# Cross-attention and a routed feed-forward: two buffers of raw weights, the weights' steps spread over the batches, a new order on VectorE and ScalarE

**Trace summary.** The page is one execution under the profiler, slowest core; times in us unless marked ns, Lnnn a source line. Parts: engine busy times, 40 slices in busy tenths (PEclk is TensorE's granted clock), DMA queues, the critical chain, the costliest instruction groups (busy, mean ns, idle before and its releaser), DMA issues.

```text
span 768.5 us, 17661 instructions
## 1 busy us (share of the span) xinstructions
PE 670.2 (87%) x4806; PEld 463.5 (60%) x4807; DVE 439.6 (57%) x1399; ACT 464.6 (60%) x771; POOL 418.1 (54%) x571
## 2 busy tenths in 40 slices
PE   1698987998988889889879889998999999999991
PEld 1676775787766767668768635554555555555550
DVE  3348676777787578788777855445333333333330
ACT  6688886687877768877877533443444444444441
POOL 4323356456565554755665257676555655555552
PEclk9899999999999999999999989999999999999997
DMA  7416745444464354366351346566666666666563
GB/s 195 110 53 183 205 119 139 133 140 115 131 179 102 105 179 125 107 164 195 114 145 52 104 96 124 93 110 106 117 111 111 111 112 111 118 110 115 106 122 56
DMA packets 51362, 94.53 MB, mean 123 GB/s; under 512 B 17024, under 2 KB 25344, under 8 KB 51312
## 3 DMA queue, kind: packets, MB, share of 16 engines
q1 hardware_dynamic: 34096, 60.02, 28.0%
q0 software_dynamic: 16400, 33.89, 24.5%
q10 hardware_dynamic: 816, 0.02, 0.1%
HBM read 61.89 MB, written 32.01 MB: 122 GB/s over the span
## 4 chain that ended last, share of the span: by engine, by line
PE 33%; issue 14%; DMA 13%; DVE 11%; POOL 6%; ACT 5%; DVEq 1%; POOLq 1%; another core or an unknown queue 1%; ACTq 0%; SPq 0%
PE bank L1416 12%; DMA out_rows<-ctx_raw,meta 8%; PE bank L1425 6%; PE bank L1270 4%; PE bank L1258 3%; DMA ctx_raw<-xf_rows,meta 3%; DMA w_raw<-in_L_ffn_w 3%; PE bank L1394 2%; PE bank L1244 2%; ACT squares L609 1%; POOL exp_f L466 1%; DVE w L984 1%; PE bank L1405 1%; POOL ctx_max L479 1%; PE bank L1216 1%
## 5 line engine op out<-in xcount | busy, mean ns | idle before, releaser
L1416 PE MATMUL bank<-w,ctxT 128*128 x756 | 174.8, 381 | 0.9 <-DVE ctxT L1169 0.9
L555 POOL DMA_INDIRECT out_rows<-ctx_raw,meta x63 | 100.3, 1593 | 104.9 <-DMA out_rows<-ctx_raw,meta 90.1
L1270 PE MATMUL bank<-ctx_part,a_part 125*112 125x512 f16 x576 | 139.4, 388 | 9.6 <-DVE a_part L860 9.3
L1258 PE MATMUL bank<-xnT,ctxT 128*125 128x224 f16 x1152 | 128.5, 272 | 6.8 <-DVE xnT L881 4.8
L1258 PEld LDWEIGHTS bank<-xnT,ctxT 128*125 128x125 f16 x1152 | 119.6, 145 | 8.1 <-issue 6.7
L1416 PEld LDWEIGHTS bank<-w,ctxT 128*128 128x128 f16 x756 | 74.3, 98 | 77.0 <-issue 2.9
L650 ACT ACTIVATE ctxT<-bank 128x1000 f16<-128x1000 f16 x96 | 95.6, 1016 | 19.7 <-PE bank L1216 19.6
L1270 PEld LDWEIGHTS bank<-ctx_part,a_part 125*112 125x112 f16 x576 | 73.3, 132 | 51.2 <-DVE x L889 5.1
L803 ACT ACTIVATE ctxT<-bank,cols 128x256 f32<-128x256 f32 x63 | 29.9, 474 | 115.2 <-issue 97.1
L1425 PE MATMUL bank<-w2s,ctxT 128*128 x378 | 91.9, 379 | 2.4 <-DVE ctxT L1174 2.4
L543 POOL DMA_INDIRECT ctx_raw<-xf_rows,meta x66 | 66.9, 1014 | 20.2 <-issue 18.6
(11 more groups left out here) (161 smaller groups left out, 1067.1 us busy)
## 6 DMA issues: line engine op xcount, KB each, us to landing
ctx_raw<-in_ctx SPq DMA_DIRECT2D x48, 448.0 KB
w_raw<-in_L_ffn_w SPq DMA_DIRECT2D x23, 512.0 KB
x<-in_x SPq DMA_DIRECT2D x16, 448.0 KB, 5.6
out_rows<-x SPq DMA_DIRECT2D x16, 448.0 KB, 4.4
xf_rows<-xf SPq DMA_DIRECT2D x16, 448.0 KB
ctx_raw<-in_ctx SPq DMA_DIRECT2D x48, 52.0 KB
meta<-route_table SPq DMA_DIRECT2D x66, 1.0 KB
ctx_raw<-xf_rows,meta POOLq DMA_INDIRECT x66
```

What stands on the lines that cost most here:

```text
L555: g.indirect_dma_start(out=out, out_offset=bass.IndirectOffsetOnAxis(ap=meta[n][:, 0:1], axis=0), in_=y_sb[n % 2], in_offset=None, compute ...
L1258: ins = t_.matmul(dst, ctxT[u][:, hc * KD + k, c * CS:c * CS + CR], xnT[u][:, hx, k, :], start=j == 0, stop=j == KD * len(PARTS) - 1)
L1270: ins = t_.matmul(O_ps[t][0:TT, :], a_part[ha][:, c, t * TT:(t + 1) * TT], ctx_part[u][hc][:, c, :], start=c == 0 and (ha, hc) == PARTS[0] ...
L1416: ins = t_.matmul(H_ps[u][:, :], rows, w, start=m == 0, stop=m == KD * len(PARTS) - 1)
```

**Old kernel.**

| what | before |
|---|---|
| measured time, median of 3 | 763.14 us |
| the profiled execution: its time, and its span | 770.2 us, 768.5 us |
| busy in the span: TensorE, VectorE, ScalarE, GpSimd | 670.2, 439.6, 464.6, 418.1 us |
| TensorE busy in the stretch 0 to 20 us | 3.81 us, granted clock 1.00 |
| TensorE busy in the stretch 20 to 60 us | 31.75 us, granted clock 0.91 |
| TensorE busy in the stretch 60 to 100 us | 37.29 us, granted clock 1.00 |
| TensorE busy in the stretch 220 to 260 us | 33.86 us, granted clock 0.96 |
| TensorE busy in the stretch 340 to 380 us | 35.64 us, granted clock 1.00 |
| TensorE busy in the stretch 500 to 600 us (second phase) | 96.86 us, granted clock 1.00 |

**Task.**

```python
x = x + tanh(g_xattn[0]) * xattn(layernorm(x), ctx, ctx)     # x: (16, 224, 512), ctx: (16, 750, 512)
x = x + tanh(g_ffn[0]) * ffn(layernorm(x), gate_w, w1, w2, w3)

def xattn(x, w1, w2):                                        # one batch: its own context serves as both weights
    a = gelu(einsum('etd,ecd->etc', x, w1), approximate=True)
    return einsum('etc,ecd->etd', a, w2)

def ffn(x, gate_w, w1, w2, w3):                              # 8 experts, top 2; w1, w3: (8, 512, 256), w2: (8, 256, 512)
    xf = x.reshape(T, D)                                     # T = 3584 rows
    top_scores, top_idx = top_k(softmax(xf @ gate_w), 2)
    scale[t, top_idx[t]] = top_scores[t]                     # zero elsewhere
    xs = scale.T[:, :, None] * xf[None]
    h = silu(xs @ w1) * (xs @ w3)
    return (h @ w2).sum(axis=0)
```

**Modification.** There are two buffers for raw weights (w_raw) and two of each scale. In each batch one matrix goes through all its steps within the batch (own_matrix); in odd batches a second one is loaded and its squares are taken (split_begin), and its other steps follow in the next batch (split_end). The sum of a weight has a place of its own in bank 7. The squares of the context are written into the low part's buffer, so the buffer for squares goes. keep_running is left out. The loop over five pairs of batches is written out. On VectorE, route_pos moves from the end of a batch to the start of the next, route_top goes ahead of the splits of the normed rows, the second a_low comes later, and several pairs of small instructions become one with a broadcast. In the front, the first norm comes ahead of the first context split, its two transposes use two banks, and GpSimd's two numberings of blocks move behind the batches.

```diff
-        w_raw = sb("w_raw", [P, KD * HID])
+        w_raw = [sb(f"w_raw{u}", [P, KD * HID]) for u in range(2)]
...
-        ctx_tot, w_tot = T_ps[0][:, spare:spare + NQ], [t[:, spare + NQ:spare + NQ + 1] for t in T_ps]
+        ctx_tot, w_tot = T_ps[0][:, spare:spare + NQ], L_ps[:, 144:145]
...
+        def matrix(n):
+            return n, (n - 1) % 3 if n else 2, (n - 1) // 3 if n else E - 1
+        def own_matrix(body, i, u, h):
+            body(*matrix(3 * h + u))
+        def split_begin(body, i, u, h):
             if u:
-                body(h * 3 + 2, 1, h)
+                body(*matrix(3 * h + 2))
+        def split_end(body, i, u, h):
+            if not u and i >= 2:
+                body(*matrix(3 * h - 1))
...
             def load_weight(n, kind, e):
-                if later(n, 1):
-                    sp.wait_ge(w_split, n)
+                if later(n, 2):
+                    sp.wait_ge(w_split, n - 1)
...
-                second_matrix(load_weight, i, u, h)
-                if not u:
-                    first_matrix(load_weight, i + 1, 1 - u, h)
+                for n in ((3 * h + 3,) if u else (3 * h + 1, 3 * h + 2)):
+                    if n >= 2:
+                        load_weight(*matrix(n))
...
             # GpSimd, behind the batches
-            batches(pool, step, seq, POOL_STEPS)
+            batches(pool, step)
+            pool.wait_ge(small_made, B * 4 - 4)
+            g.iota(bidx[:, :], pattern=[[1, NBM]], ...)
+            g.iota(landed_at[:, :], pattern=[[16, NBM // 2 + 1], [0, 2]], ...)
...
             # ScalarE, the squares of the context
-                a.activation(squares[0:CR, :].rearrange("p (c d) -> p c d", c=2), ctx_raw[0:CR, 2 * q:2 * q + 2, :], ACT.Square,
+                if later(i, 2):
+                    act.wait_ge(attn_part, (i - 2) * NQ + q + 1)
+                a.activation(ctx_part[i % 2][1][:, 2 * q:2 * q + 2, :], ctx_raw[0:CR, 2 * q:2 * q + 2, :], ACT.Square,
                              accum_out=ctx_sum[0:CR, q:q + 1]).then_inc(ctx_sum_ready, 1)
...
             # ScalarE, step
-                late_matrix(late_tot_out, i, u, h)
-                ctx_high_part(i + 1, w, 0)
-                late_matrix(weight_high, i, u, h)
-                ctx_high_part(i + 1, w, 1)
-                gelu(i, u, 1)
+                else:
+                    ctx_tot_out(i + 1)
+                    ctx_high_part(i + 1, w, 0)
+                    ctx_high_part(i + 1, w, 1)
+                    gelu(i, u, 1)
+                split_end(weight_tot_out, i, u, h)
                 ctx_high_part(i + 1, w, 2)
+                own_matrix(weight_squares, i, u, h)
+                split_end(weight_high, i, u, h)
                 ctxT_out(i + 1, w, 0)
                 ctxT_out(i + 1, w, 1)
-                if u:
-                    first_matrix(weight_squares, i, u, h)
+                own_matrix(weight_tot_out, i, u, h)
+                gelu(i, u, 2)
                 if later(i, 1):
                     xfT_out(i * 4, 0)
-                gelu(i, u, 2)
+                own_matrix(weight_high, i, u, h)
+                split_begin(weight_squares, i, u, h)
...
             # VectorE, step
                     residual(j, w)
-                if not u and later(i, 1):
+                if later(i, 3):
+                    route_pos(i - 3, w, (i - 3) // 2)
+                if later(i, 1):
                     stats2(j)
                 a_low(i, u, 0)
-                late_matrix(weight_scale, i, u, h)
-                if u:
-                    stats2(j)
+                if not later(i, 1):
+                    a_low(i, u, 1)
                 context_low(i + 1, w, 0)
-                context_factors(i + 1, w)
+                if later(i, 1):
+                    context_factors(i + 1, w)
                 if later(i, 3):
                     route_scores(i - 3, w)
+                if later(i, 1):
+                    a_low(i, u, 1)
+                    norm2(j)
+                split_end(weight_scale, i, u, h)
                 context_low(i + 1, w, 1)
-                late_matrix(weight_low, i, u, h)
-                a_low(i, u, 1)
-                if later(i, 1):
-                    norm2(j)
                 stats1(i + 1, w, (h + u) * 16 + 16)
+                split_end(weight_low, i, u, h)
                 context_low(i + 1, w, 2)
+                own_matrix(weight_scale, i, u, h)
                 a_low(i, u, 2)
...
                 norm1(i + 1, w)
-                xnT_low(i + 1, i * 4 + 2, w, 0)
...
                 if later(i, 2):
                     route_top(i - 2)
+                xnT_low(i + 1, i * 4 + 2, w, 0)
+                own_matrix(weight_low, i, u, h)
                 xnT_low(i + 1, i * 4 + 3, w, 1)
-                if not u:
-                    first_matrix(weight_scale, i, u, h)
-                if later(i, 2):
-                    route_pos(i - 2, u, h - 1)
...
             # TensorE, step
-                ctx_total(i + 1)
-                late_matrix(late_total, i, u, h)
+                if later(i, 1):
+                    ctx_total(i + 1)
                 scores(i, u, 1)
...
+                split_end(weight_total, i, u, h)
                 attend(i, u, 0)
-                late_matrix(total_taken, i, u, h)
+                if not later(i, 1):
+                    ctx_total(1)
                 trans_ctx(i + 1, w, 0)
                 trans_ctx(i + 1, w, 1)
                 scores(i, u, 2)
+                own_matrix(weight_total, i, u, h)
...
                 trans_ctx(i + 1, w, 2)
-                if u:
-                    first_matrix(weight_total, i, u, h)
+                rows_norm1(i + 1, i * 4 + 2, 0)
                 trans_ctx(i + 1, w, 3)
-                rows_norm1(i + 1, i * 4 + 2, 0)
                 attend(i, u, 2, (0,))
                 rows_norm1(i + 1, i * 4 + 3, 1)
                 attend(i, u, 2, (1,))
                 trans_ctx(i + 1, w, 4)
-                if not u:
-                    first_matrix(weight_total, i, u, h)
                 trans_ctx(i + 1, w, 5)
-                if u:
-                    keep_running(i, w)
                 if later(i, 2):
                     rank(i - 2)
```

More of the change, by code:

```diff
@@ L189, in build @@
         bmap = sb("bmap", [1, 3, NBM], I32)
-        bidx, landed_at = sb("bidx", [1, NBM]), sb("landed_at", [1, NBM + 2])
-        cnt_mapped, mapped, m_base = sb("cnt_mapped", [1, E]), sb("mapped", [1, E + 1]), sb("m_base", [1, 1])
+        bidx, landed_at, mapped, m_base = (xn[0:1, 0, lo:lo + n] for lo, n in ((4 * NBM, NBM), (5 * NBM, NBM + 2), (6 * NBM + 2, E + 1), (6 * NBM + E + 3, 1)))
+        cnt_mapped = sb("cnt_mapped", [1, E])
         meta_all = sb("meta", [P, RING, 2], I32)
@@ L227, in build @@
         a_high, a_split, xn_high = sem("a_high"), sem("a_split"), sem("xn_high")
-        w_last_loaded = sem("w_last_loaded")
-        w_loaded, w_sum_ready, w_tot_made, w_gsum_ready, w_scaled = (sem(n) for n in ("w_loaded", "w_sum_ready", "w_tot_made", "w_gsum_ready", "w_scaled"))
+        w_loaded = [sem(f"w_loaded{u}") for u in range(2)]
+        w_sum_ready, w_tot_made, w_gsum_ready, w_scaled = (sem(n) for n in ("w_sum_ready", "w_tot_made", "w_gsum_ready", "w_scaled"))
         w_high, w_split, cols_ready = (sem(n) for n in ("w_high", "w_split", "cols_ready"))
@@ L254, in build, with batches @@
         added = [sem(f"added{u}") for u in range(2)]
[L256 to L271, removed]
+        def batches(eng, body):
+            for i in range(B - 1):
                 body(i, i % 2, i // 2)
         def raw(n, kind):
-            src = ctx_raw[:, AHEAD:AHEAD + 2, :].rearrange("p a d -> p (a d)") if isinstance(n, int) and n == 3 * E - 1 else w_raw[:, :]
-            return src.rearrange("p (k n) -> p k n", k=(KD, KD, KH)[kind])
+            return w_raw[n % 2][:, :].rearrange("p (k n) -> p k n", k=(KD, KD, KH)[kind])
+        def matrix(n):
+            return n, (n - 1) % 3 if n else 2, (n - 1) // 3 if n else E - 1
         def weight_at(kind, e, part):
@@ L343, in _ @@
                 load_ctx(1, q)
-            first_matrix(load_weight, 0, 0, 0)
+            for n in range(2):
+                load_weight(*matrix(n))
             def store_rows(j):
@@ L371, in step @@
                     load_ctx(i + 2, NQ - 1)
-                second_matrix(load_weight, i, u, h)
-                if not u:
-                    first_matrix(load_weight, i + 1, 1 - u, h)
[L376 to L381, removed]
+                for n in ((3 * h + 3,) if u else (3 * h + 1, 3 * h + 2)):
+                    if n >= 2:
+                        load_weight(*matrix(n))
+            for i in range(B - 1):
                 step(i, i % 2, i // 2, i + 2 < B)
-            sp.wait_ge(ctx_split, B * NQ)
-            sp.dma_start(raw(3 * E - 1, 1), w3[bass.ds((E - 1) * D, D), :].rearrange("(k p) n -> p k n", p=P)).then_inc(w_last_loaded, 16)
             store_rows(B - 2)
@@ L874, in norm1, with xnT_low @@
```

(48 more changed lines are left out.)

131 lines of the change are left out of this document (45 added, 86 removed).

**Effect.** New time over old: 0.9532, so faster.

The changed kernel took 728.16 us (median of 4 runs, 726.69 to 728.40) against 763.01 us for the kernel before beside it: a ratio of 0.9532 with a 95% interval of 0.9509 to 0.9556, 34.9 us less. The predicted range held the time; the terms of the sum did not come out as predicted, and most of what follows is about that.

What follows compares the result with a forecast made beforehand. TensorE was taken to set the pace in the first phase, though not alone; savings of 6 + 8 + 6.5 + 3, about 24 us off 763.1, gave 739 us, between 722 and 757.

Steps and rivals of the forecast that it cites:

- The weight's load, and with it the clock: First phase: loading the weight a batch ahead into a second buffer ends TensorE's 6.1 us wait for the weight's squares.
- The 8 us of clock: Score products at half clock after the weight's load: some 1.7 us in each of about five pairs of batches, an estimate.
- The fill products: 168 products ahead of the rank product, costing 10.5 us; 6.5 us gained without them, 4 us given back to the mask wait.
- The strongest way to the other side: Without fill products TensorE's clock falls in every odd batch and attention products starve; about 770 us; slower had chance 0.08.
- Its other half: The later second a_low split starves the attention products: 1 us of wait in 14 batches.
- The wait for the normed rows: TensorE's 8.8 us wait for xn in the first phase, said to be untouched and to stay.
- the mask comes earlier: VectorE finds the top two before the last two splits of the normed rows, with fewer instructions, so TensorE's 6.1 us mask wait shrinks.
- The start: First 20 us, where TensorE worked 3.81 us: an earlier norm with a second bank is worth some 3 us.
- The second phase: The part after the 16 batches, from about 445 us: said not to change.
- The sum of 24 us: Whole gain: 6 for the weight wait, 8 for clock, 6.5 for fill products, 3 for the front, off 763.1 us.

**Why the prediction was right in its time and wrong in its reasons.**

**The main cause**, the largest single share of the 34.9 us though less than half of it, is the place of the weight's steps in the batch. In the kernel before, ScalarE made a matrix's high part late in the batch, in even batches as its very last step, and VectorE, which needs it for the low part, waited: 22.7 us in thirteen batch lengths, with two buffers and a written-out loop, but in the old order. In odd batches the search for the mask stood behind that low part. Of a weight's steps on ScalarE six fell between the gate products of an odd batch and those of the next even one, and three between these and the next odd ones; the first stretch took 28 us and the second 22. Moving only these steps ahead in the batch made it four and five and all stretches 23.2 to 24.6 us long, and took the kernel from 749.8 to 739.3 us: 10.5 us of the 34.9 by the times, 12.9 by the ratios to the kernel before on each chip.

What TensorE gained by it in the thirteen lengths was not less waiting. It was idle for 25.5 us before the move and 25.6 us after, because a wait of 16.7 us for the bank of the small transposes took the place of most of the waits for the mask, the split scores and the normed rows. Its same products took 8.0 us less, with the granted clock at 1.00 throughout, where it had been 0.94 in four of the six long stretches. So the edit is shown to be the cause; that it works by shorter products at full clock is what one pair of traces shows, and why the new waits let the clock stay up was not tested. Stretches of nearly equal length alone do not do it: with only the routing's order changed most were 25.4 to 25.6 us, and the kernel took 766.1 us.

No single step carries the rest: the loop written out 8.7 us (762.4 to 753.7 us), two buffers in the old order 4.0 us (to 749.8 us), the start 5.3 us (the changed kernel with the old start took 733.4 us), and the remaining edits in the batch 7.0 us by the times and 6.4 by the ratios (joined small instructions, earlier row transposes, another place of the second split of the scores, some smaller moves, no fill products: 739.3 us without them and 732.3 us with them, both with the old routing order and on two chips). Which of these remaining edits carries the 7 us stays open.

**The weight's load, and with it the clock: mis-sized.** The prediction gave the second buffer 6 us of TensorE's wait and 8 us of half-speed clock behind it. With the loop written out, two buffers alone brought 4.0 us. The load did leave the path; ScalarE's wait of 12.5 us for it in thirteen batches fell to 7.7 us with the loop alone and to nothing with two buffers. But the step failed that took the end of that wait for time gained: in odd batches the weight's split on VectorE stood ahead of the mask all the same, and TensorE's waits for the mask (5.5 and 5.6 us), the split scores (6.0 and 6.0 us) and the split of the normed rows (3.4 and 3.4 us) were the same before and after the second buffer. The 8 us of clock were mis-sized and not kept. The trace of the kernel before has three groups of 24 score products at half clock in the thirteen lengths (4.1 to 4.2 us each), not five, and they are gone with the loop written out, before any second buffer. The move of the weight's steps brought full clock, but the whole change does not keep it: the granted clock in the thirteen lengths was 0.98 before and 0.97 after, and in the changed kernel groups of attention products run slow behind the wait for the small bank (6 in 2.1 to 2.8 us, in place of 1.46).

**The fill products: wrong.** The prediction counted 6.5 us for them. Put back into the changed kernel they cost nothing (727.4 against 728.2 us). Of their 9.0 us in the thirteen lengths 4.3 came out of TensorE's wait for the bank of the small transposes (27.2 to 22.9 us), and its other products took some 8 us less, at a granted clock of 0.99 in place of 0.97. Taken out of the kernel with two buffers in the old order they made it slower by 7.2 us: the wait for the mask grew from 5.6 to 13.5 us, and the first 24 score products of every even batch then ran at half clock. The strongest way to the other side that the prediction named, a clock that falls in every odd batch without them, was real in the old order; in the changed kernel the mask is there when the rank product comes, and that form of it is gone. Its other half, attention products that starve for a later second split of the scores, did not come: in the changed kernel the profile lists no wait of TensorE for a split of the scores. The change does not make that split later, as was said of it; from batch 1 on it stands ahead of the second context split and the weight's low part on VectorE, which it followed in the kernel before. The wait for the normed rows, 8.8 us, which the prediction let stay, did not stay either: over the same stretch (60 to 400 us) the transposes in the changed kernel wait 29.5 us, by the profile for their bank.

**The order on VectorE: the mask comes earlier, but by another edit.** The prediction let the mask come earlier because the search for the top two moved ahead of the splits. That move does end the wait for the mask, but alone, in the old order, it made the kernel 16.3 us slower (766.1 us); with the weight's steps at their new places (and the old start) the kernel took 732.3 us with the old routing order and 733.4 us with the new one, and in the ratios on the two chips the old order is even 6 us better. What lets the mask come is the weight's high part being made earlier on ScalarE, so that VectorE no longer waits for it ahead of the search: with only these steps moved, TensorE's wait for the mask fell from 5.6 to 2.3 us in the old routing order.

**The loop: not counted.** That the change writes out the loop over five pairs was said in its description and is in no term of the sum. It brought 8.7 us. In the kernel before, waits in which the profile shows no releaser stood in the loop at the same places on several engines: 10.3 us on VectorE before the split of the normed rows, 5.7 us on TensorE, 2.4 us on ScalarE; all three are gone with the loop. They add up to more than 8.7 us; they stand side by side on several engines, and that execution was a long one (770.2 us). The Trainium skill (Runtime: NRT & Kernel Launch, section Instruction fetch mechanics) says that a taken branch whose target isn't at hand makes the engine wait for a fetch, and that kernels prefer unrolled code for that. The trace agrees as far as these waits go with the loop; that they are a fetch, no run here shows.

**The start: right in kind, too small.** 3 us were predicted, 5.3 measured by the times (7 by the ratios). The first score products came 2.4 us earlier than in the kernel before (17.84 against 20.25 us), and with the old start put back the gate products of batch 0 came 6.5 us later. The edit of batch 0 that goes with it (the second gelu no longer behind the sum of the next batch's squares) was not run apart from the earlier norm. **The second phase: right.** It took 320.7 and 319.2 us.

The sum of 24 us therefore held two terms that were too large by some 16 us together (14 predicted and 4.0 measured for the buffer with its clock, 6.5 and nothing for the fill products), and lacked three: about 9 us for the loop, 10 to 13 for the weight's steps, 6 to 7 for the remaining edits. That the measured time lies within the range is luck: the errors offset each other.

**What to carry to other kernels.**

When every engine goes through its work in order, a step that is off the critical path for its result can still set the pace by its place in the queue: look for a place where nobody waits behind it before buying buffers for it (here moving the steps gave 10.5 us and the second buffer alone 4.0). A second buffer ends the wait that the trace names, and shows its worth only if nothing else in the same queue ends at the same time; write out a short loop first, as a change of its own, since waits without a releaser can hide there on all engines at once. Filling products on TensorE are worth what the clock behind the wait is worth, so take them out after the wait is gone, not before: here that cost nothing, and before it cost 7.2 us. And look at busy time as well as idle time: a gain can stand in products that run at full clock while the sum of the waits stays the same.

**What the runs showed that was not expected.**

The same edit had different effects in two surroundings: leaving the fill products out cost 7.2 us in the old order and 0.8 us (no difference) in the new one. Writing out the loop also shortened a wait that looked like a transfer's: ScalarE's wait for the weight fell from 12.5 to 7.7 us with the same single buffer. And a kernel whose TensorE kept full clock through all thirteen batch lengths (only the weight's steps moved, mean granted clock 0.986 over the span) was 11 us slower than the changed one (739.3 against 728.2 us), whose clock was 0.970: the granted clock alone does not rank two orders. What TensorE waits for in the changed batch is the small bank, 27.2 us in thirteen lengths, and the chain shows a weight's high part on ScalarE in front of the copy that frees it. Moving that copy ahead was not tried. It could not give back all of the wait: ahead of the transposes of the normed rows, where most of it stands, those rows themselves were ready only 0.7 to 1.7 us before the bank came free, some 15 us in all, an estimate from the ends of both in the trace.
